# An eight-core decoder: four layer norms and the store folded into the stages around them, context and gate prepared ahead, the context network in halves

## The chip, the cores and the metric

One Trainium2 chip, all 8 cores, each with its own eighth of the batch (8 of 64 sequences, 64 tokens of 128 numbers each) and no traffic between cores. The metric is the device time of the slowest core in microseconds (us), as the median of several executions; lower is better.

## What is computed

```python
# x, ctx: (64, 64, 128); each core has 8 sequences of them
x = layernorm(x + attention(x))                 # 16 heads of 64, rotary
x = layernorm(x + cross_attention(x, ctx))      # 16 heads of 8
x = layernorm(x + soft_mixture(x))              # starts with a layer norm of its own: xn = layernorm(x)*gamma+beta
x = layernorm(x + delta_block(x))               # gated delta rule, then a gated network
x = layernorm(x + gelu_tanh(x @ ctx.T) @ ctx)   # context network, per sequence
x = layernorm(x + picked_experts(x))            # 8 experts each pick their 16 best tokens of each group of 64
# layernorm(y) = (y - mean) / sqrt(var + 1e-5) over the 128 numbers
# picked_experts: p = softmax(x @ gate.T); g, m = top 16 of p per expert; out[m] += g * (gelu(x[m] @ w1) @ w2)
```

## The kernel before

The state `X` is one tile of 128 x 512: its 128 rows (partitions) are the features, its 512 columns the core's tokens. So sums over features (means, variances) are TensorE matmuls with a constant matrix: `k.centring` (subtracts the mean) or `k.ones_mean` (the mean, in all rows).

The program is a row of stages that run one after the other. `Stage` allocates tiles and semaphores, and each stage has a `Block` in which every engine has its own instruction stream, in the order written by hand. A stage ends with a barrier of all five engines: TensorE (PE), VectorE (DVE), ScalarE (ACT), GpSimd (POOL) and SyncE (SP, which issues the DMAs). Within a stage engines wait for one another by semaphores; a wait holds back all that stands behind it on its engine. In the profile the instruction at a stage's edge is a branch of L65. `k.warm` (L50) issues matmuls on an idle tile, 128 x 512 in bf16, whose result nobody reads; they stand where TensorE would otherwise sit idle.

The stages that matter here, in order of time:

- `layer_norm` (L87) is a stage of its own, called four times: ahead of the soft mixture, behind the delta output, behind the context network and at the end. Two halves of 256 tokens each: centre (L110), square on ACT (L120), variance (L113), `Ln` (L124), `Exp` (L127), and the multiply into `X` on DVE (L133). (The norm after the first attention and the one after the mixture lie inside those stages already.)
- `mixture_inputs` (tiles `mixin_...`, `route_...`) makes the mixture's own norm of `X`: average (L1066), subtract on DVE (L1117), square (L1159), variance (L1073), `Ln` (L1163) and `Exp` (L1167), scale (L1122), then on POOL gamma and beta (L1104) and a square (L1109), and from that the unit vectors: L1080, L1128, `Ln` (L1171), `Exp` (L1175), L1132. The slot vectors `mu` are made unit vectors beside it (L1184 and L1186 on ACT).
- `delta_output` (tiles `dout_...`) ends the delta block with a gated network in eight units, `up` (L3005) and `down` (L3015) on PE, `Silu` (L3042) on ACT, product (L3082) on DVE, and `finish` (L3067), which adds half of the result to `X`. SP loads the experts' 4 MB meanwhile.
- `context_mlp` (tiles `cmlp_...`): all 512 tokens as one group. It loads ACT's function table for the gelu (L3196), turns the context (L3150), keeps it (L3126), then `hidden` (L3164), gelu (L3201), table load back (L3204), `output` (L3179), add (L3133).
- `picked_experts` (tiles `topk_...`): the gate is turned (L3265), `X` is turned into token rows (L3267, kept by ACT at L3416), scores (L3271), softmax, top 16 by DVE, one-hot rows (L3400), which are turned (L3290), kept (L3421) and used to gather the picked tokens (L3299, kept at L3424 on ACT and L3404 on DVE); then the expert loop (`hidden` L3310, gelu L3430, `output` L3321, L3408), and at the end the results are turned (L3336), kept (L3434), scattered back (L3343) and added to `X` (L3411).
- `store_tokens` turns `X` into token rows (L3455), copies them (L3463) and issues one DMA (L3470).

ACT holds one set of functions at a time, and a change of set is an `ACT_TABLE_LOAD` in its stream; `Ln`, `Exp`, `Square` and `Copy` need none between them. A matmul of fp32 stands as two records in the trace, a transpose and a bf16 one as one.

## Time and profile before

| | us |
|---|---|
| median of 3 runs | 363.91 (363.23 to 364.62) |
| the profiled execution, its own time | 362.99 |
| its span on the slowest core (core 2) | 361.2 |
| spans of the eight cores | 355.3 to 361.2 |
| granted TensorE clock, mean of the cores | 0.941 to 0.952 |
| DMA, mean over the span | 29 GB/s |

The span runs from the first to the last instruction of a core; the execution's own time is 1.8 us longer than the span of its slowest core. All rows below are core 2's. The clock is a share of full speed. Times in a timeline are in us from the span's start, and brackets say how long the engine sat idle ahead of the row and what released it.

### The profile page before, as it was taken

The numbers are of one execution on the slowest core, as the hardware profiler recorded it, in microseconds if no ns is written. First come the engines' busy times: TensorE is split into PE (matmuls) and PEld (weight loads), VectorE is DVE, ScalarE is ACT, GpSimd is POOL, SyncE is SP. The second block draws the span as 40 slices with busy tenths as digits, with TensorE's granted clock in tenths as the row PEclk, the third lists the DMA queues.
The fourth block names the chain that finished last, engine by engine and source line by source line (L and its number), as shares of the span: only waits on it lengthen the run. The fifth ranks groups of instructions, "written<-read, shape, count | busy, mean of one in ns | idle before, by whom it ended". The sixth has DMA issues, their size and how long they took to land. (4 is left out here: it accounts for less than half of the span.)

```text
span 361.2 us, 9252 instructions; the slowest of 8 cores (355.3 to 361.2 us)
## 1 busy us (share of the span) xinstructions
PE 298.8 (83%) x3797; PEld 204.4 (57%) x3797; DVE 208.1 (58%) x523; ACT 163.0 (45%) x328; POOL 98.8 (27%) x127
## 2 busy tenths in 40 slices
PE   6899789678866779797978797888989979877994
PEld 3356565335433448244655774766869647444982
DVE  3899640487036723636888989699976333234112
ACT  3435434444354764635631422229474443541332
POOL 3696543064024043106000369621020010001000
PEclk9999999998999989999896889699999998898998
DMA  7610000080000000002000000000000069000001
GB/s 168 115 40 4 4 5 3 11 185 2 0 1 1 0 2 2 2 0 89 0 3 0 2 2 2 3 2 5 4 3 6 0 194 268 5 2 0 0 2 29
DMA packets 22147, 10.49 MB, mean 29 GB/s; under 512 B 11472, under 2 KB 20120, under 8 KB 22106
## 3 DMA queue, kind: packets, MB, share of 16 engines
q1 hardware_dynamic: 21746, 9.64, 10.8%
q8 instruction: 30, 0.49, 0.6%
q10 hardware_dynamic: 360, 0.27, 0.3%
q14 instruction: 11, 0.09, 0.1%
HBM read 9.64 MB, written 0.26 MB: 27 GB/s over the span
## 5 line engine op out<-in xcount | busy, mean ns | idle before, releaser
L50 PE MATMUL psum<-idle 128*128 128x512 bf16 x164 | 48.8, 410 | 2.8 <-PEq L65 1.6
L2052 PE MATMUL psum<-dr_kq,dr_kSq 64*64 64x64 f32 (+1 forms) x640 | 24.0, 235 | 5.9 <-DVE dr_CT_low L2694 3.1
L2052 PEld LDWEIGHTS psum<-dr_kq,dr_kSq 64*64 64x64 f32 (+1 forms) x640 | 22.2, 144 | 10.1 <-issue 6.6
L50 PEld LDWEIGHTS psum<-idle 128*128 128x128 bf16 x164 | 15.4, 103 | 20.4 <-issue 9.4
L1595 DVE SCALAR_TENSOR_TENSOR dr_charge<-dr_spent,dr_charge 128x32 f32<-128x32 f32 x64 | 12.2, 191 | 2.0
L953 POOL TENSOR_TENSOR xattn_exp<-xattn_exp,xattn_row_inv 128x512 f32<-128x512 f32 x8 | 8.2, 1042 | 18.9 <-DVE xattn_row_inv L929 18.9
L1599 DVE SCALAR_TENSOR_TENSOR dr_spent<-dr_charge 128x32 f32<-128x32 f32 x63 | 12.1, 191 | 2.1
L2524 POOL TENSOR_TENSOR dr_decay<-dr_alpha 128x256 f32<-128x256 f32 x4 | 3.3, 824 | 33.7 <-DVE dr_alpha L2592 33.7
L256 PE MATMUL psum<-attn_k,attn_q 32*64 32x64 f32 x512 | 9.0, 219 | 3.8 <-issue 3.3
L2671 DVE TENSOR_TENSOR dr_kq<-dr_kq,dr_decay 128x512 f32<-128x512 f32 x12 | 10.1, 859 | 2.9 <-PE psum L2052 2.9
L256 PEld LDWEIGHTS psum<-attn_k,attn_q 32*64 32x64 f32 x512 | 8.2, 133 | 5.5 <-issue 4.8
L133 DVE TENSOR_TENSOR X<-ln_rstd,psum 128x256 f32<-128x256 f32 x8 | 3.0, 417 | 14.3 <-ACT ln_rstd L127 14.3
L346 DVE SCALAR_TENSOR_TENSOR attn_q_part<-psum,attn_bias_columns,attn_rope 128x1024 f32<-128x1024 f32 x8 | 10.0, 1280 | 2.0 <-PE psum L228 1.7
L391 POOL TENSOR_TENSOR attn_exp<-attn_exp,attn_row_inv 128x1024 f32<-128x1024 f32 x4 | 7.6, 1902 | 11.7 <-DVE attn_row_inv L382 11.7
L386 POOL TENSOR_TENSOR attn_q<-attn_q_part 128x1024 f32<-128x1024 f32 x4 | 9.4, 2359 | 3.6 <-DVE attn_q_part L346 3.6
L346 DVE SCALAR_TENSOR_TENSOR attn_k_part<-psum,attn_bias_columns,attn_rope 128x1024 f32<-128x1024 f32 x8 | 9.9, 1265 | 0.0
L2309 ACT ACTIVATE dr_sq<-psum 128x256 f32<-128x256 f32 x8 | 2.8, 383 | 15.1 <-DVE dr_CT_low L2694 15.1
L3408 DVE COPY topk_outs<-psum 128x128 f32<-128x128 f32 x8 | 2.3, 291 | 12.6 <-PE psum L3321 12.6
L386 POOL TENSOR_TENSOR attn_k<-attn_k_part 128x1024 f32<-128x1024 f32 x4 | 9.5, 2363 | 0.0
L3005 PE MATMUL psum<-dout_zT,room 128*128 128x256 f32 x32 | 8.6, 400 | 0.6 <-DVE dout_zT L3061 0.6
L876 PE MATMUL psum<-xattn_probsT,cross_v 64*32 64x128 f32 x64 | 5.7, 291 | 3.9 <-ACT xattn_probsT L964 3.9
L333 DVE SCALAR_TENSOR_TENSOR X<-psum,attn_bo_centred,attn_first_left 128x256 f32<-128x256 f32 x2 | 1.0, 483 | 13.4 <-ACT attn_first_left L329 13.4
(441 smaller groups left out, 788.9 us busy)
## 6 DMA issues: line engine op xcount, KB each, us to landing
experts_w<-in_L_ffn_w_dram SPq DMA_DIRECT2D x16, 256.0 KB, 6.3
room<-in_L_attn_Wff_dram SPq DMA_DIRECT2D x3, 256.0 KB, 3.4
attn_x_rows<-in_x_dram SPq DMA_DIRECT2D x1, 256.0 KB, 4.4
attn_wq_rows<-in_L_attn_Wq_dram SPq DMA_DIRECT2D x1, 256.0 KB, 5.0
attn_wk_rows<-in_L_attn_Wk_dram SPq DMA_DIRECT2D x1, 256.0 KB, 6.0
attn_wv_rows<-in_L_attn_Wv_dram SPq DMA_DIRECT2D x1, 256.0 KB, 7.9
attn_wo_rows<-in_L_attn_Wo_dram SPq DMA_DIRECT2D x1, 256.0 KB, 6.0
ctx_rows<-in_ctx_dram SPq DMA_DIRECT2D x1, 256.0 KB, 5.7
```

The costliest lines, as they stand in the source:

```text
L50: self.nc.tensor.matmul(out, self.idle[:, :], self.idle[:, :].unsqueeze(1).to_broadcast([P, 512 // P, P]), start=True, stop=True)
L256: last = nc.tensor.matmul(S_BANK[side * AK:(side + 1) * AK, h // 2, cols], q[r, p, c, cols], key[r, p, c, cols], start=(c == 0), stop=(c = ...
L346: dve.scalar_tensor_tensor(parts[kind][half][:, :, :], k.bank[half][:, :].unsqueeze(1).to_broadcast([P, 2, N]), w.columns[:, at:at + 1], s ...
L386: pool.tensor_tensor((q, key)[kind][:, p, :, :], parts[kind][0][:, :, :], parts[kind][1][:, :, :], ALU.add).then_inc(roped, 1)
L391: pool.tensor_tensor(flat(expd[p % 2]), flat(expd[p % 2]), by_row(inv), ALU.mult).then_inc(probs_ready, 1)
L876: last = nc.tensor.matmul(k.psum[heads, 5 + j, 0:W].rearrange("p (h b q) -> p h b q", b=2, q=T)[:, :, b, :], (v_crossed if j ^ b else v)[r ...
L953: pool.tensor_tensor(probs, probs, inv[c][:, :, :].unsqueeze(3).to_broadcast([P, GH, 4, T]), ALU.mult).then_inc(probs_ready[c], 1)
L1595: dve.scalar_tensor_tensor(charge[:, pos, :], spent[1 - u][:, :], -DECAY, charge[:, pos, :], ALU.mult, ALU.add).then_inc(charged, 1)
L1599: dve.scalar_tensor_tensor(spent[u][:, :], charge[:, pos, :], 2.0 * THRESHOLD, charge[:, pos, :], ALU.is_gt, ALU.subtract).then_inc(spent_ ...
L2052: last = nc.tensor.matmul(out[into[j], :, n, :], kS[x][r, n, keys], rhs[r, :, 1, :, :], start=True, stop=True)
L2671: dve.tensor_tensor(right, right, pair[:, :, 0].unsqueeze(1).unsqueeze(3).to_broadcast([P, 2, HB * (LR >> l), L]), ALU.mult).then_inc(scal ...
L3005: nc.tensor.matmul(k.bank[2 * (n % 2) + m][:, 0:G], wt[:, at], group(zT, n // C), start=True, stop=True).then_inc(ready, 1)
```

## The change

The stage `layer_norm` and its four calls are gone, and `store_tokens` too.

- **Mixture.** The norm ahead of the mixture and the mixture's own norm are made of one centring and one variance v. The inner one, a norm of a norm, comes from `Ln(v*(1+eps) + eps*eps)`; the outer one, which becomes `X`, from a second `Ln` and `Exp` per half (`invert_out`) and a multiply (`residual`).
- **Delta output.** Ahead of it PE turns the context (two warming matmuls fewer) and DVE keeps it; the centring of half 0 stands between the last two `down`; the norm stands at the stage's end, and behind its `Exp` ACT loads the table for the gelu of the next stage.
- **Context network** in two halves of 256 tokens, with the gate's transpose and the two masks of the next stage in it, and the norm at its end.
- **Picked experts.** Scores ahead of the token rows; one-hot rows, their turned rows and the gathering in two halves; results centred by matmul (L3347 of the changed kernel) where they were only turned, scattered with the operands exchanged (L3355), so that the sum comes out in token rows; sum, square, reduce, `Ln`, `Exp` and multiply in two halves, each with a DMA of its own.

```diff
-            def average(g):
-                if g >= 3:
-                    pe.wait_ge(centred, g - 2)
-                nc.tensor.matmul(mean[g % 3][:, :], k.ones_mean[:, :], group(k.X, g), start=True, stop=True
-                                 ).then_inc(mean_ready, 1)
+            def subtract_mean(g):
+                nc.tensor.matmul(centre[g][:, :], k.centring[:, :], group(k.X, g), start=True, stop=True
+                                 ).then_inc(centre_ready, 1)
...
             for i in range(NG + 4):
                 if i < NG:
-                    average(i)
+                    subtract_mean(i)
                 if 1 <= i <= NG:
                     variance(i - 1)
+                if i == NG:
+                    k.warm(k.bank[2], 4)
...
-            def centre(g):
-                dve.wait_ge(mean_ready, g + 1)
-                dve.tensor_tensor(group(f.xn, g), group(k.X, g), mean[g % 3][:, :], ALU.subtract).then_inc(centred, 1)
+            dve.memset(both_eps[:, :], LN_EPS * LN_EPS).then_inc(const_ready, 1)
...
-                dve.tensor_tensor(group(f.xn, g), group(f.xn, g), rstd[g % 2][:, :], ALU.mult).then_inc(scaled, 1)
+                dve.tensor_tensor(group(f.xn, g), centre[g][:, :], rstd[g % 2][:, :], ALU.mult).then_inc(scaled, 1)
+
+            def residual(g):
+                dve.wait_ge(out_rstd_ready, g + 1)
+                dve.tensor_tensor(group(k.X, g), centre[g][:, :], rstd_out[g][:, :], ALU.mult).then_inc(out_ready, 1)
 
...
             for i in range(NG + 6):
-                if i < NG:
-                    centre(i)
                 if 2 <= i < NG + 2:
                     scale(i - 2)
+                if 4 <= i < NG + 4:
+                    residual(i - 4)
                 if i == 4:
                     dve.wait_ge(mu_summed, 1)
                     dve.tensor_scalar(mu_n2[:, :], mu_bank, float(D), 1e-24, ALU.mult, ALU.max).then_inc(mu_floored, 1)
...
+            def invert_out(g):
+                act.activation(log_out[g][:, :], var[g][:, :], ACT.Ln, bias=k.ln_eps[:, :]).then_inc(out_log_ready, 1)
+                act.wait_ge(out_log_ready, g + 1)
+                act.activation(rstd_out[g][:, :], log_out[g][:, :], ACT.Exp, scale=-0.5).then_inc(out_rstd_ready, 1)
 
...
-                act.activation(log[g % 2][:, :], var[g % 2][:, :], ACT.Ln, bias=k.ln_eps[:, :]).then_inc(log_ready, 1)
+                act.activation(log[g % 2][:, :], var[g % 2][:, :], ACT.Ln, scale=1.0 + LN_EPS, bias=both_eps[:, :]
+                               ).then_inc(log_ready, 1)
...
+                if NG < i <= 2 * NG:
+                    invert_out(i - NG - 1)
...
-            k.warm(k.bank[0], 4)
+            pe.wait_ge(k.ctx_loaded, 16)
+            for n in range(NT):
+                last = nc.tensor.transpose(k.bank[5][:, n * D:(n + 1) * D], k.ctx_rows[:, n, :], k.eye[:, :])
+            last.then_inc(ctx_turned, 1)
+            k.warm(k.bank[0], 2)
...
+            def subtract_mean(g):
+                pe.wait_ge(added, g + 1)
+                nc.tensor.matmul(centre[g], k.centring[:, :], group(k.X, g), start=True, stop=True).then_inc(centre_ready, 1)
+
             up(0)
+            pe.wait_ge(ctx_kept, 1)
             for n in range(1, UNITS):
                 up(n)
                 down(n - 1)
+            subtract_mean(0)
             down(UNITS - 1)
-            k.warm(k.bank[0], 2)
+            k.warm(k.bank[2], 2)
+            subtract_mean(1)
+            for g in range(NG):
+                pe.wait_ge(ln_squared, g + 1)
+                nc.tensor.matmul(var[g], k.ones_mean[:, :], ln_sq[g][:, :], start=True, stop=True).then_inc(var_ready, 1)
+            k.warm(k.bank[2], 4)
...
             act.preload_act_table_set(LOG_EXP)
+            for g in range(NG):
+                act.wait_ge(centre_ready, g + 1)
+                act.activation(ln_sq[g][:, :], centre[g], ACT.Square).then_inc(ln_squared, 1)
+            for g in range(NG):
+                act.wait_ge(var_ready, g + 1)
+                act.activation(ln_log[g][:, :], var[g], ACT.Ln, bias=k.ln_eps[:, :]).then_inc(ln_log_ready, 1)
+            for g in range(NG):
+                act.wait_ge(ln_log_ready, g + 1)
+                act.activation(ln_rstd[g][:, :], ln_log[g][:, :], ACT.Exp, scale=-0.5).then_inc(ln_rstd_ready, 1)
+            act.preload_act_table(ACT.Gelu_apprx_tanh)
...
+                if g == NG:
+                    dve.wait_ge(ctx_turned, 1)
+                    dve.tensor_copy(k.ctxT[:, :], k.bank[5][:, :]).then_inc(ctx_kept, 1)
...
+            for g in range(NG):
+                dve.wait_ge(ln_rstd_ready, g + 1)
+                dve.tensor_tensor(group(k.X, g), centre[g], ln_rstd[g][:, :], ALU.mult).then_inc(normed, 1)
```

The context network and the experts' stage:

```diff
+            for g in range(LNG):
                 hidden(g)
-                if g >= 1:
-                    output(g - 1)
-            output(NG - 1)
-            k.warm(k.bank[7], 3)
+            pe.wait_ge(k.loaded["gate"], 16)
+            nc.tensor.transpose(GATE_TURNED, k.topk_gate_rows[:, :], k.eye[0:FE, 0:FE]).then_inc(gate_turned, 1)
+            k.warm(k.bank[0], 1)
+            for g in range(LNG):
+                output(g)
+            k.warm(k.bank[0], 1)
+            pe.wait_ge(gateT_ready, 1)
+            for g in range(LNG):
+                pe.wait_ge(added, g + 1)
+                nc.tensor.matmul(centre[g], k.centring[:, :], group(g), start=True, stop=True).then_inc(centre_ready, 1)
+            for g in range(LNG):
+                pe.wait_ge(squared, g + 1)
+                nc.tensor.matmul(var[g], k.ones_mean[:, :], sq[g][:, :], start=True, stop=True).then_inc(var_ready, 1)
+            k.warm(k.bank[4], 4)
...
-            act.preload_act_table(ACT.Gelu_apprx_tanh)
-            for g in range(NG):
+            for g in range(LNG):
                 act.wait_ge(h_ready, g + 1)
...
             act.preload_act_table_set(LOG_EXP)
+            for g in range(LNG):
+                act.wait_ge(centre_ready, g + 1)
+                act.activation(sq[g][:, :], centre[g], ACT.Square).then_inc(squared, 1)
...
         @block.tensor
         def _(pe):
-            pe.wait_ge(gate_loaded, 16)
-            nc.tensor.transpose(k.bank[2][:, 0:FE], gate_rows[:, :], k.eye[0:FE, 0:FE]).then_inc(gate_turned, 1)
-            for n in range(NT):
-                last = nc.tensor.transpose(X_ROWS[:, n * D:(n + 1) * D], k.X[:, n * TT:(n + 1) * TT], k.eye[:, :])
-            last.then_inc(x_turned, 1)
-            pe.wait_ge(gateT_ready, 1)
             for n in range(NT):
                 last = nc.tensor.matmul(GATE[:, n * FE:(n + 1) * FE], k.X[:, n * TT:(n + 1) * TT], gateT[:, :],
                                         start=True, stop=True)
             last.then_inc(scored, 1)
+            for n in range(NT):
+                last = nc.tensor.transpose(X_ROWS[:, n * D:(n + 1) * D], k.X[:, n * TT:(n + 1) * TT], k.eye[:, :])
+            last.then_inc(x_turned, 1)
             k.warm(k.bank[5], 3)
...
+            for h in range(2):
+                pe.wait_ge(hot_ready, h + 1)
...
+                last.then_inc(hot_turned, 1)
             k.warm(k.bank[5], 2)
...
+            for h in range(2):
+                if h == 0:
+                    pe.wait_ge(hot_kept, 1)
+                else:
+                    pe.wait_ge(hot_kept_by_dve, 1)
+                for j in range(HT):
+                    n = h * HT + j
...
+                last.then_inc(gathered, 1)
...
                 for b in range(4):
-                    last = nc.tensor.transpose(k.bank[6 + g][:, b * D:(b + 1) * D],
-                                               outs[:, 4 * g + b, :, :].rearrange("p e r -> p (e r)"), k.eye[:, :])
+                    last = nc.tensor.matmul(k.bank[6 + g][:, b * D:(b + 1) * D],
+                                            outs[:, 4 * g + b, :, :].rearrange("p e r -> p (e r)"), k.centring[:, :],
+                                            start=True, stop=True)
                 last.then_inc(y_turned, 1)
             pe.wait_ge(scatter_ready, 1)
             for g in range(B // 4):
                 pe.wait_ge(y_rows_ready, g + 1)
                 for b in range(4):
-                    last = nc.tensor.matmul(k.bank[0][:, (4 * g + b) * T:(4 * g + b + 1) * T], y_rows[g][:, b, :],
-                                            scatter[:, 4 * g + b, :], start=True, stop=True)
+                    last = nc.tensor.matmul(k.bank[g][(b % 2) * T:(b % 2 + 1) * T, (b // 2) * D:(b // 2 + 1) * D],
+                                            scatter[:, 4 * g + b, :], y_rows[g][:, b, :], start=True, stop=True)
                 last.then_inc(out_ready, 1)
-            k.warm(k.bank[5], 3)
...
+            act.preload_act_table_set(LOG_EXP)
             for g in range(B // 4):
                 act.wait_ge(y_turned, g + 1)
                 act.activation(y_rows[g][:, :, :].rearrange("p b d -> p (b d)"), k.bank[6 + g][:, :], ACT.Copy
                                ).then_inc(y_rows_ready, 1)
 
-            act.preload_act_table_set(LOG_EXP)
...
+            square(0)
+            square(1)
+            inverse_root(0)
+            inverse_root(1)
...
         @block.sync
         def _(sync):
-            for g in range(NG):
-                sync.wait_ge(kept, g + 1)
-                sync.dma_start(out[:, 4 * g:4 * g + 4, :], rows[:, 4 * g:4 * g + 4, :]).then_inc(stored, 16)
-            sync.wait_ge(stored, 16 * NG)
+            for g in range(2):
+                sync.wait_ge(rows_ready, g + 1)
+                sync.dma_start(out[:, g * HT:(g + 1) * HT, :], rows[:, g * HT:(g + 1) * HT, :]).then_inc(stored, 16)
+            sync.wait_ge(stored, 32)
```

Three places as the built programs have them (line, operation, out<-in, shape; the changed kernel's line numbers are its own). First ACT from the norm ahead of the mixture to the slot vectors' pair, `mu_log` and `mu_inv`, behind which the unit vectors' `Ln` and `Exp` follow in both. Before:

```order
L120 ACTIVATE ln_sq<-psum 128x256 x2
L124 ACTIVATE ln_log_var<-psum,ln_eps 128x256 x2
L127 ACTIVATE ln_rstd<-ln_log_var 128x256 x2
L65 UNCONDITIONAL_BRANCH
L1151 UNCONDITIONAL_BRANCH
L1159 ACTIVATE mixin_spare<-route_xn 128x256 x2
L1163 ACTIVATE mixin_spare<-psum,ln_eps 128x256
L1167 ACTIVATE mixin_spare<-mixin_spare 128x256
L1163 ACTIVATE mixin_spare<-psum,ln_eps 128x256
L1167 ACTIVATE mixin_spare<-mixin_spare 128x256
L1184 ACTIVATE mixin_mu_log<-mixin_mu_n 128x256
L1186 ACTIVATE mixin_mu_inv<-mixin_mu_log,mixin_unit_bias 128x256
```

Now:

```order
L1111 ACTIVATE mixin_spare<-psum 128x256 x2
L1120 ACTIVATE mixin_spare<-psum,mixin_both_eps 128x256
L1125 ACTIVATE mixin_spare<-mixin_spare 128x256
L1120 ACTIVATE mixin_spare<-psum,mixin_both_eps 128x256
L1125 ACTIVATE mixin_spare<-mixin_spare 128x256
L1114 ACTIVATE mixin_log_out<-psum,ln_eps 128x256
L1116 ACTIVATE mixin_rstd_out<-mixin_log_out 128x256
L1114 ACTIVATE mixin_log_out<-psum,ln_eps 128x256
L1116 ACTIVATE mixin_rstd_out<-mixin_log_out 128x256
L1144 ACTIVATE mixin_mu_log<-mixin_mu_n 128x256
L1146 ACTIVATE mixin_mu_inv<-mixin_mu_log,mixin_unit_bias 128x256
```

Twelve operations of 256 columns ahead of that pair became ten, without an edge among them, and four of the ten, the outer norm's, now stand between the inner norm's `Exp` and the pair.

Second ACT from the end of the delta output to the end of the context stage. Before:

```order
L3042 ACTIVATE dout_act<-psum 128x256 x8
L3044 ACT_TABLE_LOAD
L65 UNCONDITIONAL_BRANCH
L116 UNCONDITIONAL_BRANCH
L120 ACTIVATE ln_sq<-psum 128x256 x2
L124 ACTIVATE ln_log_var<-psum,ln_eps 128x256 x2
L127 ACTIVATE ln_rstd<-ln_log_var 128x256 x2
L65 UNCONDITIONAL_BRANCH
L3194 UNCONDITIONAL_BRANCH
L3196 ACT_TABLE_LOAD
L3201 ACTIVATE cmlp_hid<-psum 128x256
L3204 ACT_TABLE_LOAD
```

Now:

```order
L3021 ACTIVATE dout_act<-psum 128x256 x8
L3023 ACT_TABLE_LOAD
L3026 ACTIVATE dout_ln_sq<-psum 128x256 x2
L3029 ACTIVATE dout_ln_log<-psum,ln_eps 128x256 x2
L3032 ACTIVATE dout_ln_rstd<-dout_ln_log 128x256 x2
L3033 ACT_TABLE_LOAD
L65 UNCONDITIONAL_BRANCH
L3189 UNCONDITIONAL_BRANCH
L3193 ACTIVATE cmlp_hid<-psum 128x128 x2
L3195 ACT_TABLE_LOAD
L3198 ACTIVATE cmlp_sq<-psum 128x256 x2
```

Of the two edges (L65 and the branch behind it) one is left, and the gelu's table load moved from behind an edge to ahead of it.

Third PE at the end of the delta output. Before:

```order
L3015 MATMUL psum<-dout_hid,room 128x256
L3005 MATMUL psum<-dout_zT,room 128x256 x2
L3015 MATMUL psum<-dout_hid,room 128x256 x2
L50 MATMUL psum<-idle 128x512 x2
L65 UNCONDITIONAL_BRANCH
L106 UNCONDITIONAL_BRANCH
L110 MATMUL psum<-X,centring 128x256 x2
L113 MATMUL psum<-ln_sq,ones_mean 128x256 x2
L50 MATMUL psum<-idle 128x512 x4
```

Now:

```order
L2983 MATMUL psum<-dout_hid,room 128x256
L2973 MATMUL psum<-dout_zT,room 128x256 x2
L2983 MATMUL psum<-dout_hid,room 128x256
L2990 MATMUL psum<-X,centring 128x256
L2983 MATMUL psum<-dout_hid,room 128x256
L50 MATMUL psum<-idle 128x512 x2
L2990 MATMUL psum<-X,centring 128x256
L3003 MATMUL psum<-dout_ln_sq,ones_mean 128x256 x2
L50 MATMUL psum<-idle 128x512 x4
```

The centring of half 0 comes ahead of the last `dout_hid` matmul, which `finish` of half 1 waits for.

## Rows read from the trace of the kernel before

**Rows 1.** The page: busy time of each engine, and the norms' multiply among the costliest groups.

```profile
PE 298.8 (83%) x3797; PEld 204.4 (57%) x3797; DVE 208.1 (58%) x523; ACT 163.0 (45%) x328; POOL 98.8 (27%) x127
...
L133 DVE TENSOR_TENSOR X<-ln_rstd,psum 128x256 f32<-128x256 f32 x8 | 3.0, 417 | 14.3 <-ACT ln_rstd L127 14.3
```

**Rows 2.** Windows: stretch, length, busy per engine, then granted clock, DMA share, GB/s.

```profile
306.52:311.08 4.56, 3.72 (x13) 1.90 (x12) 0.75 (x3) 2.32 (x6) 0.00 (x0) 0.81 0.06 19
...
333.49:348.43 14.94, 14.56 (x128) 14.37 (x129) 2.33 (x8) 4.78 (x8) 0.00 (x0) 1.00 0.00 0
```

**Rows 3.** Timeline (start, length, engine, line), ScalarE: norm and start of mixture.

```profile
99.92 0.91 ACT L124 ACTIVATE ln_log_var<-psum,ln_eps 128x256 f32<-128x256 f32 x2 [0.36 <-PE psum L113]
...
104.67 0.47 ACT L1163 ACTIVATE mixin_spare<-psum,ln_eps 128x256 f32<-128x256 f32 x1 [0.42 <-PE psum L1073]
...
105.99 0.42 ACT L1167 ACTIVATE mixin_spare<-mixin_spare 128x256 f32<-128x256 f32 x1
...
107.44 0.42 ACT L1184 ACTIVATE mixin_mu_log<-mixin_mu_n 128x256 f32<-128x256 f32 x1 [1.04 <-DVE mixin_mu_n L1142]
...
110.03 0.42 ACT L1171 ACTIVATE mixin_spare<-mixin_spare 128x256 f32<-128x256 f32 x1 [0.28 <-DVE mixin_spare L1128]
```

**Rows 4.** Timeline, end of the delta output, its norm and the context stage's start.

```profile
305.25 0.34 PEld L3015 LDWEIGHTS psum<-dout_hid,room 128*128 128x128 f32 x2 [0.53 <-DVE dout_hid L3082]
...
306.10 0.42 DVE L3067 TENSOR_TENSOR X<-X,psum 128x256 f32<-128x256 f32 x1 [0.91 <-PE psum L3015]
...
306.89 1.31 PE L110 MATMUL psum<-X,centring 128*128 128x256 f32 x4 [0.30 <-PEq L65]
...
309.89 0.71 ACT L127 ACTIVATE ln_rstd<-ln_log_var 128x256 f32<-128x256 f32 x2
...
311.37 1.28 ACT L3196 ACT_TABLE_LOAD   x1 [0.76 <-PEq L65]
...
312.91 0.76 PE L3164 MATMUL psum<-X,cmlp_ctxT 128*64 128x64 f32 x16 [0.26 <-DVE cmlp_ctxT L3126]
```

**Rows 5.** Timeline, ScalarE, another stage: a table load and the operation behind it.

```profile
149.92 1.28 ACT L1716 ACT_TABLE_LOAD   x1
151.21 0.47 ACT L1723 ACTIVATE dr_gate<-psum,bu 64x256 f32<-64x256 f32 x1
```

**Rows 6.** Timeline, context stage and the norm behind it.

```profile
314.16 1.29 PE L3179 MATMUL psum<-cmlp_hid,ctx_rows 64*128 64x64 f32 x16
...
315.51 0.75 DVE L3133 TENSOR_TENSOR X<-X,psum 128x256 f32<-128x256 f32 x2 [2.65 <-PE psum L3179]
...
319.74 0.75 DVE L133 TENSOR_TENSOR X<-ln_rstd,psum 128x256 f32<-128x256 f32 x2 [3.48 <-ACT ln_rstd L127]
```

**Rows 7.** Timeline, head of the picked experts' stage.

```profile
320.81 0.20 PE L3265 MATMUL psum<-eye,gate_rows 8*128 8x8 f32 x1 [1.06 <-PEq L65]
...
320.95 0.66 PE L3267 MATMUL psum<-eye,X 128*128 128x128 f32 x4
...
321.44 1.04 PE L3271 MATMUL psum<-topk_gateT,X 128*128 128x8 f32 x8
...
321.64 0.60 ACT L3416 ACTIVATE topk_x_rows<-psum 128x512 f32<-128x512 f32 x1 [1.62 <-PE psum L3267]
...
322.97 0.23 ACT L3418 ACTIVATE topk_exp<-topk_shifted 128x32 f32<-128x32 f32 x1 [0.73 <-DVE topk_shifted L3361]
...
328.07 2.01 PE L50 MATMUL psum<-idle 128*128 128x512 bf16 x5
```

**Rows 8.** Timeline, expert loop, end of that stage, last norm and store.

```profile
333.49 2.94 PE L3310 MATMUL psum<-topk_picked,experts_w 128*128 128x128 f32 x24 [0.48 <-DVE topk_picked L3404]
...
348.43 1.09 PE L3336 MATMUL psum<-eye,topk_outs 128*128 128x128 f32 x8 [0.39 <-DVE topk_outs L3408]
...
351.87 0.69 DVE L3411 TENSOR_TENSOR X<-X,psum 128x512 f32<-128x512 f32 x1 [3.50 <-PE psum L3343]
...
358.46 0.40 SPq L3470 DMA_DIRECT2D out_dram<-store_rows  x1
```

326 lines of the change are left out of this document (146 added, 180 removed).

## The prediction

> **What bounds the kernel now.** I read the page's busy shares first. TensorE is busy for 83% of the span, VectorE for 58% and ScalarE for 45% [rows 1], so no engine is full, and TensorE's share holds warming matmuls that compute nothing. Then the costliest groups: VectorE stands idle for 14.3 us ahead of the norms' multiply, for ScalarE's `Exp` [rows 1]. Four stages of one norm each cause that, 3.6 us a time. So in the parts touched the bound is a chain in which each small operation waits for the one before on another engine, with stage edges in it. Third the windows: the expert loop is 14.94 us long with TensorE busy for 14.56 at a granted clock of 1.00 [rows 2]; the change does not touch it. Last the timelines of the four stretches that it does touch [rows 3, 4, 6 to 8]. I shift the later rows to their new places and look for what is late next. All five engines meet at each edge, so every microsecond saved ahead of one is saved at the end, on every core alike.
>
> **Mixture.** The separate norm's `Ln` starts at 99.92, the inner norm's at 104.67 [rows 3]. With one centring and one variance the inner `Ln` takes the first place: 4.75 us gained, which holds one edge, a multiply, a mean and a subtraction. Against it stand two added pairs of `Ln` and `Exp` on ScalarE, queued ahead of the slot vectors' pair. A pair costs 0.47 + 0.42 and gaps, 0.93; two cost 1.86. In the old times ScalarE is free at 106.41, the end of L1167 [rows 3], and the slot pair then starts at 108.27 and not at 107.44. It takes 0.96, the first unit vectors' pair behind it 0.96 too, so the second `Ln` of L1171 starts at 110.2 where it stood at 110.03: 0.2 lost. The two added multiplies (0.42 each) lie in VectorE's waits, the four added warming matmuls in TensorE's. **Gain 4.5** (bounds 4.0, if POOL's two operations are held up as well, and 4.8, if the pairs hide altogether).
>
> **Delta output, its norm, the table load.** The context's four transposes and the copy that keeps them (0.7 us) lie where TensorE had warming matmuls and VectorE waited for a norm: nothing. The centring of half 0 stands ahead of the last `down`. That `down` started at 305.25 [rows 4]; a centring takes 0.52 there (the 1.31 of two, less overlap), and about half lies in TensorE's idle 0.53 ahead of it: the last `down` and `finish` come 0.28 later, `finish` ends at 306.80. The centring of half 1 then needs no edge and no centring ahead of it: 306.89 and not 307.41. The rest of the chain is the same operations, so `Exp` ends at 310.08 and not at 310.60, the end of L127 [rows 4], 0.52 earlier. Now the table load of 1.28 us comes, ahead of the edge: it ends at 311.36, when VectorE, done at 310.56, has long been waiting. Before, it began at 311.37, behind the edge, under the context's transposes and copy. The edge took 0.29 (VectorE's last multiply ended at 311.08), so `hidden` starts at 311.66 and not at 312.91 [rows 4]. **Gain 1.25**, with the load as what is late next. Bounds: 2.05, if the edge does not wait for the load (rivals), and 0.5, if `finish` slips by another 0.7.
>
> Here a row and a rule differ. A load starts at 149.92, takes 1.28, and the next `ACTIVATE` starts at 151.21, 0.01 behind its end [rows 5]. The Trainium skill ("ScalarE: Activation LUTs", "What ACT_TABLE_LOAD costs") adds a drain of about 1.38 us to the load's 1.28 for every change of set. By that this term would be an estimate of -0.1 and not +1.25, since the drain would stand ahead of the edge too; the row shows none, and I go by the row.
>
> **Context network in halves, and its norm.** Before: from `hidden` at 312.91 to the end of the add at 316.26 [rows 6], 3.35 us. Now: eight `hidden` matmuls in 0.76 and a short transpose and a warming matmul behind them let `output` of half 0 start at about 1.05 (the gelu of half 0 is done by 0.8, an estimate from half of the 0.76 and twice a hand-over), then 0.6 per half (1.29 for eight [rows 6]), and each half's add may start 0.77 behind the start of its matmuls (1.35 for eight [rows 6], less four); the second ends at 2.82. That is 0.53 less. The norm starts without an edge (0.37, from 306.52 to 306.89 [rows 4]) and with half 0 centred already (0.43, two of the 0.22 under End): of these 0.80 about 0.08 goes for the wait on the add, and the chain from the second centring on stays. From `hidden` to the norm's end at 320.49 it was 7.58; now 6.33. **Gain 1.25** (0.8 to 1.6). The masks (0.6 us of VectorE) and the table load behind the gelu (free at 2.4, wanted at 3.1) have cover.
>
> **Scores ahead of token rows.** Scores take 0.9 of TensorE [rows 7], the transposes' result comes 0.69 behind their start (320.95 to 321.64), so ScalarE keeps the token rows from 1.59 to 2.19, and the softmax's `Exp`, which stands behind that on ScalarE, starts at 2.2 into the stage; before, at 2.16 (322.97, the stage's first row standing at 320.81). The scores come 0.6 earlier, and a queue eats it: **0** (-0.5 to +0.3).
>
> **One-hot rows in halves.** Ahead of their turning stand five warming matmuls of 2.01 us [rows 7], which end after the one-hot rows are there, so the earlier first half is hidden. Keeping them in halves on two engines and gathering in halves saves half a copy each, but two more warming matmuls ahead of the gathering hold it nearly where it is: **0.3** (0 to 0.6).
>
> **End.** The fp32 centring costs 0.22 each where a transpose cost half: the expert loop has twelve fp32 matmuls of that size in 2.94 [rows 8]. Before, VectorE's add started 3.44 behind the first transpose (348.43 to 351.87) and took 0.69, 4.13 in all. Now: four centrings until 0.9, four until 1.8, 0.3 to ScalarE (an estimate: what a matmul's record holds beyond its share of the row), its copy of 0.60 as L3416's [rows 7] with 0.15 back, four scatter matmuls 0.9 and 0.23 to VectorE, add of half 1 0.42: 4.40. Then square 0.47, reduce 0.43 (256 columns, as L3067's 0.42 [rows 4]), two pairs of small `Ln` and `Exp` at 0.23 each as L3418 [rows 7], the last three of which count, with hand-overs 0.5, multiply 0.45: the second DMA is issued at 6.3. Before, the one DMA was issued 10.03 behind the same start (358.46) [rows 8]. Gone are two edges, centring, variance, turning and a copy: 3.7 gained. The DMA itself ended 2.74 after its issue; half the bytes may save 0.2 (0 to 0.7). **Gain 3.9** (3.2 to 4.5).
>
> **Sum.** 4.5 + 1.25 + 1.25 + 0 + 0.3 + 3.9 = 11.2 us. The profiled execution took 362.99 us, 361.2 of it span, and becomes 351.8; the median, 0.9 above it, goes from 363.91 to 352.7. The low bounds add to 8.0 (355.9), the high ones to 13.9 (350.0).
>
> **Rivals.**
>
> *The edge does not wait for the table load* (0.12). If ScalarE's sequencer reports at the edge while the load runs, the stage starts 0.8 earlier (310.56 + 0.29 against 311.66): 351.9. For it: the loads at the ends of stages before never came last, so no row speaks. Against it: no stage waits for the multiplies of the one before by semaphore, so an edge must mean that an engine is done.
>
> *The clock takes a part back* (0.12). The norm's stage at 306.52 ran at a granted clock of 0.81 [rows 2], and the five warming matmuls at 328.07 took 0.40 each [rows 7], where 512 columns at 2.4 GHz are 0.21; cores differ by 6 us in span with the same program. With the pauses gone TensorE works more densely, and 3 us more at the lower level give 355.7. Against it: these stretches lie at different places on each core, and nothing in the rows ties them to density.
>
> *A closed engine behind each load* (0.05). Should ScalarE stay shut behind a load for as long again as the load, the edge behind the delta output comes 1.28 later and the square in the context stage 0.5 (3.66 against 3.1): 1.8 less gain, 354.5. Rows 5 speak against it. The Trainium skill's page on ScalarE, named above, is this rule, and by its figure the loss would be an estimate of 2.0.
>
> *Slower than before* (0.03): the expert loop falls to the lower clock. It runs at 1.00 now with TensorE 97% busy [rows 2], behind 13 us of warming matmuls and small work. Should the shorter, changed head leave it at 1.2 GHz instead of 2.4 throughout, it lasts twice as long, 14.9 more, and the time is 363.9 - 11.2 + 14.9 = 367.6. It decides from 11.2 us on, three quarters of the loop; a loop that loses about that (0.01) gives no change.
>
> **Chances and range.** The forecast of 352.7 has 0.67, the rivals 0.12, 0.12, 0.05 and 0.03, no change 0.01. A measurement tells about 0.5%, 1.8 us, from no change. All cases but the last two are faster by more: faster 0.96, same 0.01, slower 0.03. The range takes in the summed bounds nearly whole, and with them the first three rivals: 350.2 to 355.9; the last two are left out.
>
> **What would show it.** Right: the inner `Ln` at about 99.9; the first `hidden` of the context network about 5.75 us earlier than 312.91 (4.5 + 1.25), with the table load ending last ahead of the edge; softmax's `Exp` still 2.2 into its stage; the last DMA issued about 6.3 behind the first centring of the results. Wrong: a gap of 2.6 between ScalarE's last `Exp` and that edge; ScalarE's added pairs holding up L1175's counterpart by over 0.5; a granted clock under 0.9 in the expert loop; a second DMA that takes as long from issue to end as the whole one; or a time above 356.

## The result, and the profile after

The kernel before took 363.57 us (median of 4 executions, 360.22 to 364.62), the changed one 352.69 (4 executions, 348.62 to 353.79). The ratio is 0.969, 95% interval 0.960 to 0.978: 10.9 us less in the medians, 11.6 between the two quickest. The forecast was 352.7. The profiled execution is the quickest of the four, 348.62, with a span of 346.8 on its slowest core.

In some executions the cores of a pair or a die run at a granted clock of 0.87 to 0.89 and take 10 us longer, so the terms are read from stretches between two instructions and not from totals: the shortest of the eight cores, a length that at least two of them share to 0.02.

| stretch, shortest of the 8 cores (median) | before | after | gained | forecast |
|---|---|---|---|---|
| A: last write of X by the cross attention to the first `route` matmul | 14.21 (14.34) | 9.48 (9.48) | 4.73 | 4.5 |
| B: first memset of the delta output to the first `hidden` | 22.17 (22.76) | 21.16 (21.19) | 1.01 | 1.25 |
| C: `hidden` to the expert stage's first matmul | 7.59 (7.60) | 6.56 (6.56) | 1.03 | 1.25 |
| D: that to softmax's `Exp` | 2.15 (2.16) | 2.05 (2.05) | 0.10 | 0 |
| E: first spread matmul to the expert loop | 5.18 (5.25) | 4.59 (4.59) | 0.59 | 0.3 |
| F: expert loop | 14.94 (15.24) | 14.94 (14.94) | 0 | 0 |
| G: first matmul behind the loop to the issue of the last DMA | 10.02 (10.03) | 5.89 (5.89) | 4.13 | 3.7 |
| H: that issue to the end | 2.71 (2.72) | 2.25 (2.25) | 0.46 | 0.2 |
| sum of A to H | | | 12.1 | 11.2 |

The rest is unchanged: the long stretch from `route` to the delta output is 174.9 in the median core before and 175.3 after, `Exp` to the first spread matmul 4.11 and 4.10 on the shortest core. Core 2, on which the rows before were read, had 23.41 in B and 7.90 in C.

The page after, busy time and share of the span: the shares answer to [rows 1].

```profile
PE 291.1 (84%) x3772; PEld 202.0 (58%) x3772; DVE 209.8 (60%) x527; ACT 161.7 (47%) x328; POOL 98.3 (28%) x127
```

VectorE, ScalarE and GpSimd are busy for within 2 us of as long as before, so what went there is waiting. TensorE is busy for 7.7 us less; it has 25 matmuls fewer and this core had a higher mean clock, and how much each of these makes is not taken apart. The mixture's head on ScalarE (timeline of core 4: start, length, engine, line), to be held against [rows 3]:

```profile
102.67 0.47 ACT L1120 ACTIVATE mixin_spare<-psum,mixin_both_eps 128x256 f32<-128x256 f32 x1 [0.42 <-PE psum L1025]
...
104.31 0.46 ACT L1114 ACTIVATE mixin_log_out<-psum,ln_eps 128x256 f32<-128x256 f32 x1
...
106.04 0.42 ACT L1144 ACTIVATE mixin_mu_log<-mixin_mu_n 128x256 f32<-128x256 f32 x1
...
107.99 0.42 ACT L1129 ACTIVATE mixin_spare<-mixin_spare 128x256 f32<-128x256 f32 x1
```

From the inner `Ln` to the last unit vector's `Ln` it is 5.32 (102.67 to 107.99), and was 5.36 (104.67 to 110.03). Two pairs of `Ln` and `Exp` stand in between now, and cost nothing.

The edge behind the delta output (all engines, core 4), against [rows 4]:

```profile
303.96 0.71 ACT L3032 ACTIVATE dout_ln_rstd<-dout_ln_log 128x256 f32<-128x256 f32 x2
...
304.40 0.76 DVE L3079 TENSOR_TENSOR X<-psum,dout_ln_rstd 128x256 f32<-128x256 f32 x2 [2.77 <-ACT dout_ln_rstd L3032]
304.69 1.28 ACT L3033 ACT_TABLE_LOAD   x1
...
306.27 0.69 PE L3157 MATMUL psum<-X,ctxT 128*64 128x64 f32 x16 [1.85 <-PEq L65]
306.76 0.51 ACT L3193 ACTIVATE cmlp_hid<-psum 128x128 f32<-128x128 f32 x2 [0.78 <-PE psum L3157]
```

VectorE is done at 305.16, the load at 305.97, and `hidden` starts at 306.27: the load ends last, as forecast, and 0.30 behind it the next stage runs. The Trainium skill ("ScalarE: Activation LUTs", "What ACT_TABLE_LOAD costs") adds a drain of about 1.38 us to every change of set; by that `hidden` could not start before 307.35, an estimate. The trace disagrees here too, as in [rows 5]: `hidden` starts at 306.27.

The end (DVE, ACT and SP, core 4), against [rows 8]:

```profile
340.72 0.60 ACT L3475 ACTIVATE topk_y_rows<-psum 128x512 f32<-128x512 f32 x1 [0.30 <-PE psum L3347]
```

```profile
341.39 0.42 DVE L3428 TENSOR_TENSOR topk_sums<-topk_x_rows,psum 128x256 f32<-128x256 f32 x1 [2.82 <-PE psum L3355]
342.14 0.42 DVE L3428 TENSOR_TENSOR topk_sums<-topk_x_rows,psum 128x256 f32<-128x256 f32 x1 [0.33 <-PE psum L3355]
...
343.49 1.00 DVE L3439 TENSOR_TENSOR topk_rows<-topk_sums,topk_rstd 128x256 f32<-128x256 f32 x2
```

```profile
343.94 0.96 SPq L3500 DMA_DIRECT2D out_dram<-topk_rows  x2
```

The row of SP holds two issues of 0.40 and 0.38; the second begins at 344.52. The first centring started at 338.63.

### The profile page after: what moved, and what is told of

It reads as the page before. It is cut to its first block and busy times, and to the rows that moved or that the text cites. A ratio compares the mean times of both kernels' runs of the same rounds, so it can differ in the third digit from the quotient of the medians.

```text
span 346.8 us, 9136 instructions; the slowest of 8 cores (343.2 to 346.8 us)
## 1 busy us (share of the span) xinstructions
PE 291.1 (84%) x3772; PEld 202.0 (58%) x3772; DVE 209.8 (60%) x527; ACT 161.7 (47%) x328; POOL 98.3 (28%) x127
## 5 line engine op out<-in xcount | busy, mean ns | idle before, releaser
L50 PE MATMUL psum<-idle 128*128 128x512 bf16 x151 | 44.4, 403 | 2.2 <-DVE attn_one L519 1.2
L2012 PE MATMUL psum<-dr_kq,dr_kSq 64*64 64x64 f32 (+1 forms) x640 | 22.6, 227 | 5.7 <-DVE dr_CT_low L2654 3.1
L2012 PEld LDWEIGHTS psum<-dr_kq,dr_kSq 64*64 64x64 f32 (+1 forms) x640 | 20.8, 136 | 10.0 <-issue 6.6
L50 PEld LDWEIGHTS psum<-idle 128*128 128x128 bf16 x151 | 14.0, 102 | 18.3 <-issue 7.9
L1559 DVE SCALAR_TENSOR_TENSOR dr_spent<-dr_charge 128x32 f32<-128x32 f32 x63 | 12.1, 192 | 2.1
L367 ACT ACTIVATE attn_heads<-psum,attn_bias_columns 128x512 f32<-128x512 f32 x8 | 5.1, 683 | 8.6 <-PE psum L233 8.6
L347 ACT ACTIVATE attn_v<-psum 128x512 f32<-128x512 f32 x8 | 4.8, 594 | 9.1 <-PE psum L189 9.1
L2226 ACT ACTIVATE dr_kSq<-psum 128x1024 f32<-128x1024 f32 x4 | 3.9, 1021 | 10.4 <-PE psum L1953 10.4
```

What stands on the lines that cost most here:

```text
L50: self.nc.tensor.matmul(out, self.idle[:, :], self.idle[:, :].unsqueeze(1).to_broadcast([P, 512 // P, P]), start=True, stop=True)
L1559: dve.scalar_tensor_tensor(spent[u][:, :], charge[:, pos, :], 2.0 * THRESHOLD, charge[:, pos, :], ALU.is_gt, ALU.subtract).then_inc(spent_ ...
L2012: last = nc.tensor.matmul(out[into[j], :, n, :], kS[x][r, n, keys], rhs[r, :, 1, :, :], start=True, stop=True)
```

## Experiments

Each run is one edit of the changed kernel unless said otherwise. All stretches not named kept their lengths on the cores at full clock, and there the cores agree to 0.05 us; the exceptions are A where the norms are not joined (14.2 to 14.8 before, 10.0 to 10.7 in b1 below) and H, in which single cores took up to 0.2 more. So one profiled execution tells 0.05 us of the other stretches. The executions are too few, and differ too much, to tell it of the time.

### 1. The table load behind the edge

```diff
 # delta_output, ScalarE, at its end
-            act.preload_act_table(ACT.Gelu_apprx_tanh)
 # context_mlp, ScalarE, at its head
+            act.preload_act_table(ACT.Gelu_apprx_tanh)
             for g in range(LNG):
                 act.wait_ge(h_ready, g + 1)
```

> The load of the gelu's table is issued at the head of the context stage and not at the end of the delta output. Theory (the edge waits for ScalarE's load): the stretch from the delta output's first memset to the context network's first hidden matmul falls from 21.16 by 0.8 to about 20.35, and the gelu then waits for its load, so that the next stretch, to the first scores, grows from 6.56 by 0.8 to about 7.35; the whole stays within 0.2 us. Rival 1 (the edge waits for something else, the load only lies beside it): the first stretch stays at 21.16 and the second grows by over 1. Rival 2 (ScalarE stays closed behind a load for as long again as the load): the second stretch grows by over 2 us, since the gelu comes right behind the load.

B became 20.37 (-0.79), C 7.06 (+0.50). The timeline of core 0, ScalarE:

```profile
303.20 1.28 ACT L3190 ACT_TABLE_LOAD   x1 [0.76 <-PEq L65]
304.50 0.45 ACT L3193 ACTIVATE cmlp_hid<-psum 128x128 f32<-128x128 f32 x2
```

The edge had waited for the load: without it the next stage starts 0.79 earlier, which refutes the first rival. The gelu starts 0.02 behind the load's end, which refutes the second. The cost in C was overrated, 0.50 and not 0.8. The gelu did come 0.77 later, 1.26 behind the start of `hidden` where it was 0.49, but `output` only 0.50 later, 1.59 where it was 1.09: in the changed kernel it had stood behind TensorE's own gate transpose and warming matmul and not behind the gelu. The part of the change that moved this load ahead of the edge therefore loses 0.29 us against leaving it behind.

### 2. The same load, with the next matmuls beside it

```diff
 # delta_output, TensorE, at its end, behind the norm's variances
+            for g in range(NG):
+                pe.wait_ge(normed, g + 1)
+                for n in range(G // TT):
+                    for half in range(2):
+                        c = g * G + (2 * n + half) * T
+                        last = nc.tensor.matmul(k.bank[2 + g][half * T:half * T + T, n * T:(n + 1) * T],
+                                                k.ctxT[:, c:c + T], k.X[:, c:c + T], start=True, stop=True)
+                last.then_inc(hidden_ready, 1)
 # context_mlp, TensorE and ScalarE
-            for g in range(LNG):
-                hidden(g)
-                act.wait_ge(h_ready, g + 1)
```

> The context network's hidden matmuls stand at the end of the delta output, ahead of the edge, beside the table load; only the gelu waits for the edge. Theory (the load ends last ahead of the edge, and 0.76 of matmuls behind it could lie beside it): from the delta output's first memset to the first scores 27.72 falls by 0.4 to 0.5, as the gelu then starts 0.3 behind the end of the load. Rival (the edge follows the last normed multiply, the load is hidden): the sum stays at 27.72 within 0.1.

B and C together fell from 27.72 to 27.09, by 0.63. Core 0, all engines:

```profile
302.96 1.28 ACT L3041 ACT_TABLE_LOAD   x1
...
303.15 0.78 PE L3010 MATMUL psum<-X,ctxT 128*64 128x64 f32 x16 [0.47 <-DVE X L3087]
...
304.51 0.45 ACT L3188 ACTIVATE cmlp_hid<-psum 128x128 f32<-128x128 f32 x2 [0.27 <-PEq L65]
```

Load and matmuls end within 0.31 of one another, and the gelu follows the load's end (304.24) by 0.27. In the changed kernel it had followed by 0.79 (305.97 to 306.76), which makes 0.52. The other 0.12 lies behind the gelu: `output` starts 0.48 behind the gelu's start (304.99), where it was 0.60 (307.36).

### 3. Exp ahead of the token rows

```diff
 # picked_experts, ScalarE
-            act.wait_ge(x_turned, 1)
-            act.activation(x_rows[...], X_ROWS[:, :], ACT.Copy).then_inc(x_rows_ready, 1)
             act.wait_ge(shift_ready, 1)
             act.activation(expd[:, :, :], shifted[:, :, :], ACT.Exp).then_inc(exp_ready, 1)
+            act.wait_ge(x_turned, 1)
+            act.activation(x_rows[...], X_ROWS[:, :], ACT.Copy).then_inc(x_rows_ready, 1)
```

> ScalarE makes the softmax's Exp ahead of its copy of the token rows. Theory (the queue on ScalarE eats what the earlier scores bring): from the first scores to the Exp it falls from 2.05 to about 1.55, and nothing is given back later, since the token rows are wanted 8 us on. Rival (VectorE's maximum and subtraction bound the Exp): it stays at 2.05.

D became 1.52 on all eight cores, and the stretches behind it kept their lengths: a queue on ScalarE did eat what the earlier scores brought.

### 4. One warming matmul in place of five

```diff
 # picked_experts, TensorE, ahead of the turning of the one-hot rows
-            k.warm(k.bank[5], 5)
+            k.warm(k.bank[5], 1)
             pe.wait_ge(eye_ready, 1)
```

> One warming matmul in place of five ahead of the turning of the one-hot rows. Theory (the five hide the earlier first half): the stretch from the first spread matmul to the expert loop falls from 4.59 to 4.1 to 4.3, by what the first half stands ready ahead of the fifth warming matmul. Rival (the one-hot rows themselves are the bound): it stays at 4.59. Second question: if the clock needs these matmuls, the expert loop becomes longer than 14.94 on some cores.

E became 4.07: the five did hide 0.52. For the second question there is a hint. Windows (stretch, length, busy time of PE, PEld, DVE, ACT, POOL, granted clock, DMA): E of the changed kernel's core 0, where it took 4.65 at a clock of 0.98, then E and F of this run's core 4:

```profile
316.44:321.10 4.66, 4.44 (x38) 2.96 (x37) 2.60 (x9) 1.15 (x3) 1.04 (x1) 0.98 0.01 4
```

```profile
318.08:322.15 4.07, 3.75 (x33) 2.48 (x32) 2.63 (x9) 1.15 (x3) 1.04 (x1) 1.00 0.02 4
322.15:338.92 16.77, 16.38 (x129) 16.17 (x129) 2.33 (x8) 6.06 (x9) 0.00 (x0) 0.87 0.00 1
```

On core 4 the clock was at 2.4 GHz until the loop and then at 1.2 for a part of it: 1.83 us lost in F and 0.46 in G, where 0.52 was gained. On core 0 F stayed at 14.94.

I counted cores with a loop of over 15.2 us in all profiled executions, leaving out those with a mean clock under 0.9. In this run it is 2 of 6, both of one pair; with the two combinations below (3 and 6 of 8 each), which change more than this, 11 of 22. In the changed kernel and its other edits, all with five, it is 4 of 56. But the kernel before and the two runs of experiment 7 have five as well, and there it is 6 of 22. Cores fall in pairs, so these are fewer independent cases than they look. That the missing warming matmuls make the loop's clock fall is therefore not shown.

### 5. The context network whole

```diff
 # context_mlp
-                pe.wait_ge(gelu_ready, g + 1)
+                pe.wait_ge(gelu_ready, LNG)
-                dve.wait_ge(y_ready, g + 1)
+                dve.wait_ge(y_ready, LNG)
 # likewise h_ready on ScalarE and added on TensorE
```

> The context network's two halves wait for each other at each step (gelus for both hiddens, outputs for both gelus, adds for both outputs, centrings for both adds), so that only the edge removed and the gate and context prepared ahead are left of the change there. Theory (halves are what saves most in this stage): from the first hidden to the first scores 6.56 becomes 7.5 (0.38 at the gelu, 0.25 at the output, 0.6 at the add, less what the norm's own steps absorb). Rival (the gain is that of the missing edge alone, the halves wait for the same last operation): it stays within 0.2 of 6.56.

C became 7.46: the halves are worth 0.90. The centring starts 0.15 behind the add, with no edge between them, where it started 0.32 behind it with one (core 0 of before, 315.86 to 316.18), so the edge is worth 0.17. What else the change does in C (no edge ahead of the norm, context and gate prepared ahead) is worth 7.59 - 7.46 = 0.13 in all.

### 6. The end undone, and one DMA

```diff
 # b2: transposes by k.eye, scatter into the transposed layout, one add into X,
 #     then layer_norm(k, 0) and store_tokens(k), all as in the kernel before
 # e4_one_dma, SyncE
-            for g in range(2):
-                sync.wait_ge(rows_ready, g + 1)
-                sync.dma_start(out[:, g * HT:(g + 1) * HT, :], ...).then_inc(stored, 16)
-            sync.wait_ge(stored, 32)
+            sync.wait_ge(rows_ready, 2)
+            sync.dma_start(out[:, :, :], rows[:, :, :]).then_inc(stored, 16)
+            sync.wait_ge(stored, 16)
```

> The changed kernel with the end undone: results turned by an eye, one add in the transposed layout, a norm stage and a storing stage with one DMA. Theory: the last two stretches go back from 5.87 and 2.25 to 10.0 and 2.7, 4.6 us longer, and nothing ahead of them moves. Rival (something of the gain at the end comes from the earlier stages, as the token rows kept by the one-hot part): the difference is under 4.3 us or over 4.9.

> One DMA of all token rows behind both multiplies, in place of two of a half each. Theory (half the bytes behind the last multiply are what makes the end shorter): from the last issue to the end 2.25 becomes 2.7, the issue stays 5.87 behind the first centring of the results. Rival (a DMA at the end costs the same whatever its size): the last stretch stays at 2.25 to 2.35, and the two issues save nothing.

With the end undone G is 10.02 and H 2.71 (medians 10.03 and 2.74), the values of before to 0.02, and nothing ahead moved. With one DMA the issue stays at 5.88 and H is 2.71 to 2.74, against 2.25 to 2.37 with two: half the bytes behind the last multiply bring 0.46. The Trainium skill ("DMA: Bandwidth & Descriptors", "Anatomy of one DMA — SWDGE (gpsimd) path") splits a transfer issued by GpSimd into a fixed 2.0 us and bytes over 436 GB/s. For 128 KB less that is an estimate of 0.3. These DMAs are issued by SyncE, and the trace has 0.46; it agrees in so far as half the bytes take much more than half of the time.

### 7. The mixture apart

The run labelled b1 holds less than its expectation says: the kernel before with the norm's stage ahead of the mixture left out and the mixture's own norm as it was, so that what goes on as X is not normalised there. b3 is the edit that was meant.

```diff
 # b1, the kernel before, decoder
-            layer_norm(k, k.ln_calls)
-            k.ln_calls += 1
             soft_mixture(k)
 # b3: the same, and mixture_inputs as in the changed kernel
```

> The kernel before with the mixture's part of the change alone (one centring for two norms, no norm stage ahead of it). Theory (the gain lies in that stretch and nowhere else): from the last write of X by the cross attention to the first route matmul 14.21 becomes 9.48, and all other stretches keep the length they have in the kernel before, on undisturbed cores. Rival (a part is given back further on, in the long stretch from the route to the delta output, whose loads and slots now find other work in flight): that stretch grows by over 1 us.

> The kernel before with the one centring for two norms in the mixture and no norm stage ahead of it, all else as before. Theory: from the last write of X to the first route matmul 9.48, where it was 14.21 before and 10.02 at best in the run that only left the norm's stage out; the 0.54 between these two is the mean and the subtraction that one centring replaces, and the two added pairs of Ln and Exp cost nothing. Rival (the added pairs do cost, and another part of the change hides it): more than 9.7. All other stretches as in the kernel before.

A is 14.21 before, 10.00 at best with the stage left out (10.0 to 10.7 on the cores), and 9.48 in b3 as in the changed kernel. So 4.21 of the 4.73 is the stage and 0.52 the rest of the mixture's part: one centring in place of a mean and a subtraction, less what the added pairs cost. The traces tell these two apart. From the first matmul on `X` to the inner `Ln` it was 2.43 on core 2 of before (102.24 to 104.67) and is 1.94 on core 4 of the changed kernel (100.73 to 102.67), 0.49 less, and behind that `Ln` nothing became longer, as shown above. The long stretch behind the mixture did not grow (173.9 in the median core of b1, 175.3 in b3, 174.9 before).

B, though, grew: 22.43 to 22.48 in both runs on cores at full clock, and 22.17 before, with the delta output's code unchanged. GpSimd, squares ahead of the means, core 0 of the kernel before and core 3 of b1; the first memset stood at 290.61 and 283.21:

```profile
291.68 1.18 POOL L2982 TENSOR_TENSOR dout_sq<-yT 128x256 f32<-128x256 f32 x2 [21.26 <-DVE yT L3053]
```

```profile
284.54 1.18 POOL L2982 TENSOR_TENSOR dout_sq<-yT 128x256 f32<-128x256 f32 x2 [21.58 <-DVE yT L3053]
```

1.07 and 1.33 behind the memset. It is 1.07 or 1.08 on all cores of before, and 1.32 to 1.37 on all cores of every other kernel run here that keeps these squares on GpSimd; all of those lack the norm's stage ahead of the mixture. That is where 0.27 of the forecast 1.25 in B went.

What GpSimd does in that time is in the traces. `Stage.block` (L82) has it clear the semaphores of the stages that have ended, and it does so behind the edge. The view of that line (length least/median/most in ns, first and last start), core 3 of before, whose memset is at 285.31, and of b3, 282.16:

```profile
L82 POOLq EVENT_SEMAPHORE_RANGE_CLEAR  x3: 64/218/373, 285.3 to 286.1; - x3
```

```profile
L82 POOLq EVENT_SEMAPHORE_RANGE_CLEAR  x2: 243/306/369, 282.6 to 283.1; - x2
```

The last clear ends 0.98 behind the memset in before and 1.24 to 1.28 in all the others, and the squares start 0.09 behind it, though their input is there at 0.42. So the clears hold GpSimd. Why two of them end later than three is not known: the first `DRAIN` of L82 starts 0.10 ahead of the memset in before and 0.20 behind it in the others.

### 8. Four together, then the squares on ScalarE

The changed kernel was timed again beside the first combination, which also has the centring of half 0 behind the last `down`:

> The changed kernel once more, timed in five rounds beside the next one on the same chip: 352.5 to 353 us, as each of its undisturbed stretches keeps its length (9.48, 21.16, 6.56, 2.05, 4.10, 4.59, 14.94, 5.87, 2.25), about 11 us under the kernel before.

> Four edits together: hidden matmuls ahead of the edge, Exp ahead of the token rows, one warming matmul in place of five, and the centring of half 0 behind the last down matmul of the delta output. The first three were measured alone at 0.63, 0.53 and 0.52; the fourth is new: the last down may start when its gated input is there, 0.13 earlier by the trace of the changed kernel, while the square of half 0 waits for the table load anyway. Theory: the gains add, 1.7 to 1.8 us under the changed kernel on the same chip, about 351.0. Rival (with fewer warming matmuls and shorter pauses the clock drops more often and takes it back): the undisturbed stretches are shorter by 1.7 and the median is not.

The changed kernel's shortest stretches were those of its first profile to 0.01, but the time expected for it, 352.5 to 353, missed: its executions took 353.5 to 361.6 us on that chip, median 360.7, with a pair of cores at a mean clock under 0.89 in six of eight. So its time there is no base to compare with. The combination had, from B on, 19.85, 7.30, 1.52, 4.11, 4.07, 14.94, 5.89, 2.25: 1.6 us under the changed kernel. Its median was 349.97 (7 executions, 348.66 to 352.92, no core under a mean clock of 0.92), ratio to before 0.958 (0.951 to 0.965). Whether its edits or chance kept its clock up is not shown. The fourth edit lost 0.07 in B (19.85 against 19.78). On core 1 of both traces `finish` of half 1 comes no earlier for it: the last `down` starts 0.11 sooner and takes 0.11 longer. The square of half 0, which had started with the end of the table load, now starts 0.46 behind it, and the centring of half 1 stands behind the warming matmuls, 0.24 behind its input where it was 0.06. The last run leaves it out and takes GpSimd out of the delta output:

```diff
 # delta_output
-        @block.gpsimd
-        def _(pool):
-            for g in range(NG):
-                pool.wait_ge(y1_ready, g + 1)
-                pool.tensor_tensor(sq[g % 3][:, :], group(yT, g), group(yT, g), ALU.mult).then_inc(squared, 1)
 # ScalarE, at its head
+            for g in range(NG):
+                act.wait_ge(y1_ready, g + 1)
+                act.activation(sq[g % 3][:, :], group(yT, g), ACT.Square).then_inc(squared, 1)
```

> The three edits that gained (hidden matmuls ahead of the edge, Exp ahead of the token rows, one warming matmul in place of five), the centring of half 0 back ahead of the last down (behind it the stretch was 19.85 to 19.89 and not 19.78 to 19.83), and the delta output's two first squares on ScalarE in place of GpSimd. GpSimd starts them 1.07 us behind the stage's first memset in the kernel before and 1.33 to 1.37 in every kernel without the norm stage ahead of the mixture, on all cores, though their input is there at 0.43: this stretch was 22.17 in one profile of before and 22.44 in the run of the mixture alone for this. Theory (GpSimd comes late out of the edge, whatever it waits for): ScalarE squares from 0.5 on, the first mean starts at 1.05 and not at 1.99, and the stretch from the memset to the context network's hidden matmuls falls from 19.80 to 18.9. Rival (the late start is the edge's and ScalarE shows it too, or the mean then waits for the context's transposes and warming matmuls): it falls by under 0.5. With all four, the undisturbed stretches add to 2.6 us under the changed kernel; the median should be 349.5 to 350.5.

B became 18.71 on all eight cores, 1.07 less than the 19.78 of experiment 2. ScalarE, then TensorE, of core 0:

```profile
282.16 0.75 ACT L3010 ACTIVATE dout_sq<-yT 128x256 f32<-128x256 f32 x2 [3.06 <-DVE yT L3045]
```

```profile
282.63 1.13 PE L2951 MATMUL psum<-dout_sq,ones_mean 128*128 128x256 f32 x4
```

The mean follows the stage's first matmul (281.67) by 0.96 with no pause: the clears held GpSimd, and ScalarE has none. The shortest stretches now add to 2.5 us less than in the changed kernel. The median of 6 executions was 351.46, where 349.5 to 350.5 was expected; the quickest took 347.06. The ratio to before, 0.940 (0.931 to 0.949), flatters it: before took 370.3 on that chip, with cores at a mean clock under 0.9 in ten of its eleven executions, and 363.8 in the eleventh. The window of F on core 0:

```profile
318.54:335.12 16.58, 16.20 (x129) 15.98 (x129) 2.33 (x8) 6.06 (x9) 0.00 (x0) 0.88 0.00 1
```

To the lower clock E lost 0.9 to 1.1 on seven of eight cores (on this one 5.18 at a clock of 0.71), and F 1.6 to 2.1 on six, as the rival in the first combination's expectation has it, in this one execution. Both combinations are quicker than the kernel before; by how much is open, since on both chips cores of before were at a mean clock under 0.9 in most executions. The changed kernel they beat by 1.6 and 2.5 us in stretches; in executions I can't tell the three from each other.

## Why the prediction came out, point by point

- **The time.** 352.7 was forecast, 352.69 measured. That close a hit is luck: the stretches gained 12.1 and the medians 10.9, the terms came out 0.9 us short in sum, all but the scores were off by 0.2 or more, in both directions, and executions of one kernel differ by 4 to 5 us. What the sum rests on did hold: A and B together gained 5.74 (5.75 forecast), and the table load ended last.
- **Mixture, 4.5: 4.73.** The shift of 4.75 held. The 0.2 for the added pairs was too much. Two times 0.93 = 1.86 was put for them, begun at the end of the inner `Exp`; they took 1.73 (104.31 to 106.04) and began 0.10 ahead of that end (104.41). So ScalarE caught up: at 107.99 it waits for VectorE again, as before.
- **Delta output, 1.25: 1.01.** The stage's end did what the sum said in total, 1.27 net, by two misses that cancel: from the last `down` to `hidden` 7.08 became 5.69, 1.39 gained where 1.53 was put, and `down` slipped by 0.12 where 0.28 was put. The load ended last ahead of the edge. What failed is a step that was not there: GpSimd's start at the head of the stage, behind the clears, 0.27 later in every kernel without the stage taken away 180 us earlier.
- **Context, 1.25: 1.03.** The halves brought 0.90 where the sum had 0.96 (0.53 and 0.43). The missing edge, less the wait on the add, was put at 0.29; it brought 0.17, since the centring still starts 0.15 behind the add and not 0.08, and the edge had taken 0.32 at full clock and not 0.37. With the rest it makes 0.13. The rows also mislead in their total: core 2 ran C at a lower clock, in 7.90, where a core at full clock took 7.59.
- **Scores first, 0: 0.10.** The queue on ScalarE was the right cause, shown by experiment 3.
- **One-hot halves, 0.3: 0.59.** The five warming matmuls hide 0.52 of the first half's lead, as argued; the rest of the halves brought twice what I gave them, and which of them did is not taken apart.
- **End, 3.7 and 0.2: 4.13 and 0.46.** The first of these was mis-sized in one place. The second add was to end 4.40 behind the first centring; it ended at 342.56, 3.93 behind. Up to ScalarE's second copy the sum held (2.1 forecast, 2.09 measured). From the copy's end (341.32) to the add (342.14) it took 0.82, where 0.15 + 0.9 + 0.23 = 1.28 was put, with 0.22 for each of the four scatter matmuls. These have 64 weight columns and not 128, and in the trace they start every 0.11 (341.53, 341.64, 341.75), where the centrings with 128 start every 0.22. From the add to the last issue 1.9 was entered and 1.96 measured, but the parts listed for it add to 2.5: three small `Ln` and `Exp` were counted, and in the trace only the two of the second half lie in the chain. The DMA's half was put at 0.2 and is worth 0.46.
- **The rivals.** The edge that doesn't wait for the load and the closed engine behind a load are refuted by experiment 1. The expert loop at the lower clock throughout was not seen in any run. A part of it was: F took 14.94 on all cores of the changed kernel's first profile, 15.8 to 17.8 on four cores of its second, and 15.5 to 16.2 on four cores of before. That the clock takes a part of the gain back is not shown for the change: from B to G and in A its cores lost 0.2 us in the median against their shortest stretches, those of before 2.6, and in the second profile 3.6. One profile says nothing here.

## What to carry to other kernels

Price a step in stretches of cores at full clock, since a median hides terms that miss in both directions. At a stage's edge look at who arrives last and who leaves last. The table load ahead of the edge held it for 0.79 of its 1.28 us, until work that the next stage wants was laid beside it. The first work behind an edge should not stand on the engine that clears the semaphores there. Look at warming matmuls ahead of a dense loop with the loop's clock too, and not only with the pause that they fill: with four fewer E was 0.52 us shorter, but on some cores F was 1.8 longer, and whether these two belong together needs more runs.
